# Drain sizes for background weight quantization: 6 to 4 tiles in the attention part, 2 to 4 and 2 to 3 in the feed-forward loop

**Profiler page.** How to read it: one execution, slowest core, us unless ns; L and a number is a source line. 1 busy time by engine, 2 the same in 40 slices (tenths; PEclk the granted TensorE clock), 3 DMA queues, 4 the chain that set the end, 5 groups by cost and what they waited for, 6 DMA issues and landing times.

```text
span 6735.5 us, 50650 instructions; the slowest of 8 cores (6689.3 to 6735.5 us)
## 1 busy us (share of the span) xinstructions
PE 3004.4 (45%) x11857; PEld 1188.6 (18%) x11857; DVE 3092.0 (46%) x6104; ACT 1349.2 (20%) x2703; POOL 166.0 (2%) x315
## 2 busy tenths in 40 slices
PE   5217114400143535430255555542876666666553
PEld 2003001200011212110123222210321111112321
DVE  5553554466214242348782838473433333333442
ACT  3114101012011111110112111112023333333223
POOL 0000000000100000000000000000000000000000
PEclk9658556555576767765577777766865555557676
DMA  3101010010743213120000000000200000000201
GB/s 53 36 24 30 28 41 14 15 35 24 122 104 93 70 65 109 42 89 5 19 0 29 1 29 1 19 1 21 43 13 0 0 0 0 0 0 24 40 1 50
DMA packets 101211, 217.46 MB, mean 32 GB/s; under 512 B 13506, under 2 KB 17858, under 8 KB 99906
## 3 DMA queue, kind: packets, MB, share of 16 engines
q0 software_dynamic: 39008, 102.27, 7.2%
q1 hardware_dynamic: 61922, 111.96, 5.1%
HBM read 226.26 MB, written 38.27 MB: 39 GB/s over the span
## 4 chain that ended last, share of the span: by engine, by line
DVE 35%; PE 30%; issue 13%; DMA 10%; ACT 9%; DVEq 2%; SPq 1%; POOL 1%; ACTq 0%; POOLq 0%
PE ps L350 14%; DVE QSC L913 8%; PE ps L1119 4%; PE ps L798 4%; PE ps L1098 3%; DVE xstage L1130 3%; ACT DUM L839 3%; DMA WAbB<-w2scr 2%; DVE QG L864 2%; PE psb L383 2%; ACT ROT L1105 2%; DVE QSC L887 2%; DVE QSC L889 2%; DVE QSC L904 1%; DMA xstage<-w_up 1%
## 5 line engine op out<-in xcount | busy, mean ns | idle before, releaser
L350 PE MATMUL ps<-G 128*128 128x512 f16 (+1 forms) x3328 | 811.1, 407 | 798.2 <-ACT G L779 338.8
L913 DVE TENSOR_TENSOR QSC<-QSC 128x1024 f16<-128x1024 f16 (+2 forms) x888 | 544.1, 613 | 96.8 <-DVE QSC L904 2.3
L350 PEld LDWEIGHTS ps<-G 128*128 128x128 f16 x3328 | 361.1, 110 | 1223.7 <-issue 976.0
L1105 ACT ACTIVATE ROT<-ps 128x512 f16<-128x512 f32 x640 | 375.5, 597 | 634.8 <-DVE G L1140 315.7
L350 PE MATMUL ps<-WAbB,G 128*128 128x512 f16 x1536 | 371.9, 398 | 264.7 <-DMA BR<-bq_row 162.9
L1119 PE MATMUL ps<-ROT,GV 128*65 128x512 f16 x640 | 398.0, 622 | 154.4 <-DVE ROT L1112 108.8
L383 PE MATMUL psb<-identb_s,G 128*128 128x128 f16 x640 | 82.1, 302 | 802.9 <-DVE G L394 606.0
L798 PE MATMUL ps<-WAbB,G 128*128 128x512 f16 x1024 | 288.6, 450 | 276.9 <-DMA WAbB<-w2scr 227.2
L880 ACT ACTIVATE xstage<-xstage 128x1024 f32<-128x1024 f32 (+1 forms) x68 | 70.1, 1031 | 1541.6 <-DVE ROT L873 963.6
L1098 PE MATMUL ps<-G 64*128 64x512 f16 x640 | 374.6, 606 | 0.0
L839 ACT ACTIVATE DUM<-ROT 128x512 f16<-128x512 f16 x256 | 161.1, 629 | 722.1 <-DVE ROT L821 408.0
(11 more groups left out here) (186 smaller groups left out, 4018.7 us busy)
## 6 DMA issues: line engine op xcount, KB each, us to landing
WAbB<-w2scr SPq DMA_DIRECT2D x256, 256.0 KB, 4.8
xstage<-w_gate POOLq DMA_DIRECT2D x22, 512.0 KB, 4.3
xstage<-w_up POOLq DMA_DIRECT2D x22, 512.0 KB, 4.4
WAbB<-wgoA SPq DMA_DIRECT2D x44, 256.0 KB, 3.9
wgoA<-ROT POOLq DMA_DIRECT2D x42, 256.0 KB, 2.4
ROT<-x POOLq DMA_DIRECT2D x32, 256.0 KB, 3.9
WAbB<-W POOLq DMA_DIRECT2D x32, 256.0 KB, 9.2
w2scr<-WAbB SPq DMA_DIRECT2D x32, 256.0 KB, 9.7
```

What stands on the lines that cost most here:

```text
L350: last = h.matmul(psbanks[i], lhs_list[j], rhs_list[j][i], start=(j == 0), stop=(j == nchain - 1 and not extra))
L913: lambda h: h.tensor_tensor(Q, Q, C, op=ALU.add))
L1105: lambda h, sl=sl, bk=bk: h.activation(ROT.blk(sl, 0, CW), PS[bk][:, 0:CW], AF.Exp))
```

**Starting point.**

| | before |
|---|---|
| median of 3 runs | 6757.79 us (6752.88 to 6806.28) |
| profiled execution, its own time | 6738.2 us |
| span of the slowest core in it | 6735.5 us |
| spans of the eight cores | 6689.3 to 6735.5 us |
| PE busy | 3004.4 us (45%) |
| DVE busy | 3092.0 us (46%) |
| ACT busy | 1349.2 us (20%) |
| chain that ended last | DVE 35%, PE 30%, issue 13%, DMA 10%, ACT 9% |

**Task.**

```python
# layer 0
x = layernorm(x + L0_attn_ref(x, ...))   # linear attention + Gelu feed-forward
x = layernorm(x + L0_ffn_ref(x, w_gate, w_up, w_down))
# layer 1: causal attention, then a feed-forward with sigmoid / relu^2

def fp4_quant_dequant(x):                # blocks of 16 along the last dim
    xb = x.reshape(..., BLOCK)
    scale = maximum(max(abs(xb)) / 6.0, 1e-12)
    idx = searchsorted(_MID, abs(xb / scale))      # 7 thresholds
    return _GRID[idx] * sign(xb) * scale

def L0_ffn_ref(x, w_gate, w_up, w_down):
    fp4_linear = lambda x, w: fp4_quant_dequant(x) @ fp4_quant_dequant(w).T
    return fp4_linear(silu(fp4_linear(x, w_gate)) * fp4_linear(x, w_up), w_down)
```

**Modification.** Only the counts passed to `bg_drain` differ. The seven drains of the attention part emit 4 tiles where they emitted 6. In each of the four rounds of the feed-forward loop, the head drain emits 4 where it emitted 2, and the drain after each of the two down-projection halves 3 where it emitted 2. The total stays at 68 tiles: 28 + 4 x (4 + 3 + 3), and the last drain finds none.

```diff
-            bg_drain(6)        # seven places: after the V, Q and K projections, before the
+            bg_drain(4)        # scores, before KV, before the layernorm of A, before its transposes
...
             for tc in range(TC):
-                bg_drain(2)
+                bg_drain(4)
                 for k2 in range(NK2):
...
                         ln_plain_tile(ROT, sl, R, tt)
-                    bg_drain(2)
+                    bg_drain(3)
             bg_drain()
             wq_bct[0] = False
```

More of the change, by code:

```diff
@@ L512, in phase1 @@
             proj_plain(Wq, bq_r, "brow:0", q_evac)
-            bg_drain(6)
+            bg_drain(4)
             for tt in range(TT):
```

**Outcome.** Run time went down by 1.0%.

| | before | after |
|---|---|---|
| median of all its executions | 6747.05 us | 6707.74 us |
| ratio to before | | 0.990 (95% interval 0.9866 to 0.9935) |
| profiled execution, span | 6735.5 us | 6704.6 us |
| same, DVE busy | 3092.0 us | 3091.8 us |
| same, median span of cores 0 to 3 | 6705.8 us | 6637.1 us |

What follows compares the result with a forecast made beforehand. It took one core to set the time, bound by VectorE and its stream order where the change acts; -328 + 234 + 12 = -82 us from 6758 gives 6676 us, range 6650 to 6710.

Steps and rivals of the forecast that it cites:

- Attention tiles are exposed at their full 23.4 us each, 328 us for 14: Seven attention drains, where nothing hides a tile's serial chain, give up two tiles each: 14 x 23.4 = 328 us saved.
- Ten tiles come back exposed, 234 us: Feed-forward loop: eight more tiles at round heads and two net at end-of-round and final drains return unhidden, adding 234 us.
- The rival: Attention drains: some waits only apparent, eight of 14 tiles saved (187 us), 246 us added, ending near 6817 us; no separate chance.
- A third middle tile sticks out by 2 to 5 us, 12 us over four rounds: Drain under the second down-projection: VectorE idles 21.2 and 18.9 us, so a 23.4 us tile overruns, some 12 us in all.
- the net saving of four hidden tiles: Whole change: four tiles become hidden, less what sticks out, for a sum of -82 us.
- the narrow 768-column tiles: Tile order: narrow tiles change places and may take back or add a few us; not in the sum.

**Why the prediction was right, and where it was off.**

The main cause of the measured outcome is that one quantization tile per round went from a place where nothing runs beside it to the drain between the two down-projection halves, where VectorE had idled 18 to 21 us. With that drain alone raised from 2 to 3 tiles the kernel took 0.9891 of the time before (0.9829 to 0.9953); with everything else of the change and that drain left at 2 it took 0.9983 (0.9942 to 1.0025); the whole change took 0.990 (0.9866 to 0.9935).

- **Forecast -82 us, measured -67 us (-44 to -90).** The direction and the mechanism held. The forecast of 6676 us counted from 6758 us; 0.990 of the measured 6747 us is 6680 us. The median of all executions was 6707.7 us, inside the range of 6650 to 6710 us by 2 us only. The chance of 0.68 for a gain of over 1% met a gain of 1.0%, on the border itself. That the forecast came within 4 us of 6680 us is luck: the count started 11 us too high and took off 15 us too many.
- **Attention tiles are exposed at their full 23.4 us each, 328 us for 14: held.** On core 1 the part ahead of the first W1 load became 339 us shorter. Some 11 us of that are not explained by the tile count: 3 us had been gained by the time the second tile was loaded, where nothing of the change had acted yet, two of the projections ran 2 to 3 us faster on that core, and the rest stays open.
- **Ten tiles come back exposed, 234 us: held in kind.** TensorE's wait for the Gelu evictions rose from 338.8 to 593.6 us for 11 tiles ahead of up-projections, and the last stretch became 19.5 us shorter, where one tile less is exposed. With the middle tiles the loop and its end gave back 238 us on core 1, where 246 us were forecast. The rival, by which some attention drains hide their tiles so that only eight of the 14 would be saved, falls: with the middle drain left at 2 the other moves would then have cost some 140 us, and the kernel took 0.9983 of the time before.
- **A third middle tile sticks out by 2 to 5 us, 12 us over four rounds: held in sum.** It was 11.5 us on core 1 and 7.9 us on core 5. By round it was uneven: on core 1 8.8 and 3.2 us in rounds one and two, where all three tiles are wide, and -1.5 and 1.1 us in rounds three and four, where one of the three is narrow.
- **The mis-sized term is the net saving of four hidden tiles, taken as 4 x 23.4 = 94 us.** The prediction named the narrow 768-column tiles and left them out of the sum. Their loads follow at 20.0 us. In the changed order two of the eight narrow tiles move into middle drains, so that what leaves the exposed places is two wide and two narrow tiles: 2 x 23.5 + 2 x 20.0 = 87 us, and 87 - 12 = 75 us. With the middle drain alone it is four narrow ones, 80 us, and 73 us were measured.
- **What is left between 75 and 67 us** lies well inside the interval and is not settled. Single cores scatter as much: the stages of core 1 sum to -101 us, with its mean granted clock at 0.648 before and 0.654 after, and how much of the surplus the clock makes is not shown. Core 5, compared at nearly the same clock (0.652 before, 0.650 in a second profiled execution of the changed kernel), went from 6735.5 to 6659.2 us, 76 us less. In the first profiled execution of the changed kernel cores 4 to 7 ran at a mean granted clock of 0.636 and took a median 6690.8 us, against 0.654 and 6637.1 us for cores 0 to 3. The metric takes the slowest core, so such an unevenness shows in it whatever the order of the tiles.

**What to carry to other kernels.**

Work that is fed into a stream in fixed portions is paid by place, not by amount. Find for each place which engine idles until what, and give it the portion that fits the idle time there: here 18 to 21 us took a third tile of 23.4 us nearly free, and a fourth cost its full time. A portion that holds an instruction of an in-order engine ahead of the evictions of the next stage (here an Abs ahead of Gelu) is exposed, even though the stage it delays uses neither its data nor its main engine. When portions have different sizes, follow the order through; here it decided 7 to 14 us of some 80.

**What the runs showed of the hardware.**

In one dense stretch two cores of a die ran at a lower granted clock than the other two. Busy time by stretch of the changed kernel, 262 to 332 us (Q projection), first core 3, then cores 4 and 6:

```profile
262.00:332.00 70.00, 62.00 (x279) 24.32 (x278) 27.93 (x144) 44.60 (x144) 0.00 (x0) 0.97 0.00 1
...
262.00:332.00 70.00, 68.46 (x256) 24.41 (x254) 24.99 (x128) 40.70 (x130) 0.00 (x0) 0.81 0.00 1
...
262.00:332.00 70.00, 53.03 (x240) 20.74 (x237) 32.02 (x139) 40.19 (x128) 0.00 (x0) 0.91 0.00 1
```

Core 4 was granted 0.81 and took 0.267 us for a matmul, core 3 took 0.222 us. From 270 to 310 us, where TensorE was busy throughout on every core, cores 4 and 5 stood at 0.81 and the other six at 1.00 (2.4 GHz), each core's time counted from its own start. On the chain 16 matmuls and their issue took 4.31 us on core 5 there, and 3.56 us on core 5 of the kernel before in a dense stretch.

The Trainium skill, "TensorE: Matmul & The Clock Gate", section "Seeing it yourself", tells of a current limiter that takes a whole die to 13/16 of the clock once three of its cores run dense matmuls. The trace agrees in the level (13/16 is 0.8125, the rows show 0.81 on cores 4 and 5). It does not agree in the rest, as far as the cores' own times can be laid side by side: cores 6 and 7 of the same die stood at 1.00, and in the profiled execution of the kernel before all eight cores stood at 1.00 from 310 to 350 us with TensorE busy throughout. What lowers the clock in one execution and not in another no run here shows.

A longer idle time of TensorE cost no more at the restart than a shorter one. After 152.9 us without a matmul, at a granted 0.51 (near 1.2 GHz), the first 16 matmuls of the up-projection took 6.1 us from start to start, where 16 at 1.00 take 3.5 us. After 79.7 us without a matmul in the kernel before, the first 16 took 6.1 us too. The 240 matmuls of the up-projection on the chain took 54.6 us in both.
